# Axial attention with MLP on one core: scores in quads of heads on 64-row tiles, MLP's first product as 128 channels plus a 64-channel tail

## The edit

Scores: both `kbd8` and `kbd4` hold four heads (a quad) with one mask of four columns. Quads 0 and 1 are products of 64 rows each, in rows 0 to 63 and 64 to 127 of the array, quad 2 one of 64 rows in rows 64 to 127. Each writes 4 heads x sequence columns, quad 0 into bank S0 and quads 1 and 2 into bank S0 + 1. Time attention had one bank for each token tile; now all tiles share the one area, so scores wait for the subtraction of the tile before. ScalarE's half of the spreading (`spread_rest`) is gone, and GpSimd spreads 4 blocks instead of 8 for a time group.

MLP's first product: 128 channels, then the other 64 as a tail. Each token tile has its own output bank and is a product of 128 columns; the tails of the two tiles stand in the two halves of the rows, the tail weights twice in SBUF. The bias is added in the gelu, which becomes six activations of 2 x 128 columns instead of three of 512, and there are two parts (4 and 2 blocks) instead of three, with the second one moved behind the value product. The layer norm's scaling ahead of it is three activations instead of two. Scales of this norm and the bias are loaded once at the start, by seven small transfers of their own. The core of the diff:

```diff
-        w1 = sb("w1", [P, 2, FFW])
+        w1 = sb("w1", [P, FFW])
+        w1_tail = sb("w1_tail", [P, FFW])
+        b1 = sb("b1", [P, LAYERS, MT])
...
-        gains = sb("gains", [P, 6, LAYERS, 2])
+        gains = sb("gains", [P, 4, LAYERS, 2])
+        gains2 = sb("gains2", [P, 2, LAYERS, 2])
...
+        def tail(t):
+            return slice((GT - 1 - t) * TAIL, (GT - t) * TAIL)
+        def tail_from(t):
+            return TAIL if t == 0 else P
...
             def load_mlp_weights(l):
-                sp.dma_start(w1[0:CH, :, :], chunks("W1", l, 0, FFW)).then_inc(s_wm, 16)
-                sp.dma_start(w1[CH:CH + 1, 0, :], w["b1"][bass.ds(l, 1), :]).then_inc(s_wm, 16)
+                sp.dma_start(w1[:, :], w["W1"][bass.ds(l, 1), 0:P, :].rearrange("o p n -> p (o n)")).then_inc(s_wm, 16)
+                for t in range(GT):
+                    sp.dma_start(w1_tail[tail(t), :], w["W1"][bass.ds(l, 1), P:D, :].rearrange("o p n -> p (o n)"))\
+                      .then_inc(s_wm, 16)
...
@@ -448,8 +467,14 @@
                     pe.wait_ge(x_cp["t"], g.n)
                 for c in range(2):
                     for t in range(GT):
-                        mm = pe.transpose(bank(dst, c * GTOK + t * P, c * GTOK + (t + 1) * P)[0:CH, :],
-                                          normal(k, g)[:, t, c * CH:(c + 1) * CH], ident[:, :])
+                        if k != "2":
+                            part, rows = normal(k, g)[:, t, c * CH:(c + 1) * CH], CH
+                        else:
+                            at = t * D + (0 if c == 0 else tail_from(t))
+                            part, rows = xn["2"][0][:, at:at + P], P
+                        mm = pe.transpose(bank(dst, c * GTOK + t * P, c * GTOK + (t + 1) * P)[0:rows, :],
+                                          part, ident[:, :])
                 mm.then_inc(tr_mm[k], 1)
 
             def qkv(g, part):
...
@@ -504,22 +527,22 @@
                 k = g.tile(t)
                 if t == 0:
                     pe.wait_ge(kbd_done, g.att + 1)
-                    if g.kind == "s":
-                        pe.wait_ge(kbd_act, g.N + 1)
                     pe.wait_ge(qk4_cp, g.att + 1)
 
-                if g.kind == "s" or (g.c == 0 and t == 0):
-                    pe.wait_ge(sub_done, k)
-                else:
-                    pe.wait_ge(sub_done, k - 1)
+                pe.wait_ge(sub_done, k)
+                apart(pe)
                 seq = T if g.kind == "t" else L
-                b0 = S0 + t if g.kind == "t" else S0
-                for q, kb, heads, lo in ((q8[g.u], kbd8[g.u], H8, 0), (q4[g.u], kbd4[g.u], H4, H8 * seq)):
+                wide = QUAD * seq
+                for quads in ((0, 1), (2,)):
                     for s in range(P // seq):
                         col = t * P + s * seq
-                        o = bank(b0, lo, lo + heads * seq)[s * seq:(s + 1) * seq, :]
-                        mm = pe.matmul(o.rearrange("p (h k) -> p h k", h=heads), q[:, col:col + seq],
-                                       kb[:, :, col:col + seq], start=True, stop=True)
+                        for j in quads:
+                            q, kb = (q4[g.u], kbd4[g.u]) if j == 2 else (q8[g.u], kbd8[g.u])
+                            rows = slice(0, QROWS) if j == 0 else slice(QROWS, P)
+                            at = (S0 + 1) * BANK + (j - 1) * wide
+                            o = ps[s * seq:(s + 1) * seq, at:at + wide]
+                            mm = pe.matmul(o.rearrange("p (h k) -> p h k", h=QUAD), q[rows, col:col + seq],
+                                           kb[rows, :, col:col + seq], start=True, stop=True)
                 mm.then_inc(s_mm, 1)
 
             def turn_weights(g, t):
@@ -580,22 +603,32 @@
                 mm.then_inc(wo_mm[kind], 1)
 
             def mlp_up(g, j):
                 if j == 0:
                     pe.wait_ge(x_cp["2"], g.N + 1)
                     pe.wait_ge(s_wm, (g.l + 1) * (16 * WM_DMAS))
-                if j == 2:
-                    pe.wait_ge(gelu_done, g.N * 3 + 1)
-                for m in range(2):
-                    for c in range(2):
-                        rows = CH + 1 - c
-                        mm = pe.matmul(bank((Y0, Y1)[j % 2], m * GTOK, (m + 1) * GTOK),
-                                       w1[0:rows, c, (2 * j + m) * P:(2 * j + m + 1) * P], x3[0:rows, c, :],
-                                       start=(c == 0), stop=(c == 1))
+                else:
+                    pe.wait_ge(gelu_done, g.N * UPS + 1)
+                apart(pe)
+                blocks = range(4) if j == 0 else range(4, MT)
+                def hidden(m, t):
+                    return bank((Y0, Y1)[t], m % 4 * P, (m % 4 + 1) * P)
+                for m in blocks:
+                    for t in range(GT):
+                        pe.matmul(hidden(m, t), w1[:, m * P:(m + 1) * P], x3[:, t * P:(t + 1) * P], start=m % 4 == 0,
+                                  stop=False, skip_group_check=True)
+                for m in blocks:
+                    for t in range(GT):
+                        mm = pe.matmul(hidden(m, t), w1_tail[tail(t), m * P:(m + 1) * P], x3[tail(t), GTOK:GTOK + P],
+                                       start=False, stop=True, skip_group_check=True)
                 mm.then_inc(w1_mm, 1)
 
             def mlp_down(g):
-                pe.wait_ge(gelu_done, g.N * 3 + 3)
+                pe.wait_ge(gelu_done, g.N * UPS + UPS)
                 for t in range(GT):
                     for m in range(MT):
                         mm = pe.matmul(bank(Y1, t * D, (t + 1) * D), gt[:, m, t * P:(t + 1) * P], w2[:, m, :],
@@ -639,13 +672,12 @@
                     qkv(s.new, 2)
                 if s.mlp:
                     mlp_up(s.mlp, 0)
-                    mlp_up(s.mlp, 1)
-                if s.mlp:
-                    mlp_up(s.mlp, 2)
                 if s.old_s and not (s.new_s and s.proj):
                     weights_v(s.old, 1)
                 if s.new and not (s.new_t and s.mlp):
                     qkv(s.new, 2)
+                if s.mlp:
+                    mlp_up(s.mlp, 1)
                 for g in s.opening[:1]:
                     turn("t", g, Y1)
                 if s.old_t:
@@ -770,8 +802,8 @@
             def max_sub(g, t):
                 k = g.tile(t)
                 seq = T if g.kind == "t" else L
-                b0 = S0 + t if g.kind == "t" else S0
-                sc = ps[:, b0 * BANK:b0 * BANK + HEADS * seq].rearrange("p (h k) -> p h k", h=HEADS)
+                at = (S0 + 1) * BANK - QUAD * seq
+                sc = ps[:, at:at + HEADS * seq].rearrange("p (h k) -> p h k", h=HEADS)
                 dve.wait_ge(s_mm, k + 1)
                 dve.tensor_reduce(mx[:, :], sc, AX.X, ALU.max).then_inc(max_done, 1)
                 dve.wait_ge(max_done, k + 1)
...
@@ -907,10 +939,19 @@
                 elif k == "2":
 
                     if g.c != 0:
-                        act.wait_ge(w1_mm, g.N * 3)
+                        act.wait_ge(w1_mm, g.N * UPS)
                 else:
                     layer = 0 if g.l is INIT else (g.l + 1) & (LAYERS - 1)
                 apart(act)
+                if k == "2":
+                    for rows, lo, hi, into, c in ((slice(0, P), 0, GTOK, 0, 0), (tail(0), GTOK, GTOK + P, GTOK, 1),
+                                                  (tail(1), GTOK + P, 2 * GTOK, GTOK, 1)):
+                        scale, offset = (gains2[rows, j, bass.ds(layer, 1), c:c + 1].rearrange("p o c -> p (o c)")
+                                         for j in range(2))
+                        ins = act.activation(x3[rows, into:into + hi - lo], bank(src, lo, hi)[rows, :], ACT.Identity,
+                                             scale=scale, bias=offset)
+                    ins.then_inc(x_cp[k], 1)
+                    return
                 for c in range(2):
                     pin = bank(src, c * GTOK, (c + 1) * GTOK)[0:CH, :]
                     scale, offset = (gains[0:CH, arr + j, bass.ds(layer, 1), c:c + 1].rearrange("p o c -> p (o c)")
@@ -922,7 +963,7 @@
                             .rearrange("p b l t -> p (b l) t")
                         pin = pin.rearrange("p (t l) -> p l t", t=TPG)
                     else:
-                        dst = (xs if k == "s" else x3)[0:CH, c, :]
+                        dst = xs[0:CH, c, :]
                     ins = act.activation(dst, pin, ACT.Identity, scale=scale, bias=offset)
                 ins.then_inc(x_cp[k], 1)
 
@@ -936,19 +977,13 @@
                 act.activation(q8[g.u][:, :], bank(X1, 0, GTOK), ACT.Copy, scale=QSCALE)
                 act.copy(k8[:, :], bank(X1, GTOK, 2 * GTOK)).then_inc(qk8_cp, 1)
 
-            def spread_rest(g):
-                for j in range(H8 // 2, H8):
-                    ins = act.activation(kbd8[g.u][:, j, :], bank(X1, GTOK, 2 * GTOK), ACT.Copy, scale=mask8[:, j:j + 1])
-                ins.then_inc(kbd_act, 1)
             def qk4_copy(g):
 
```

(108 more changed lines are left out.)

## The program it belongs to

```python
def _axial_attn(x, Wq, Wk, Wv, Wo, bo, mode):        # 12 heads of 16
    q, k, v = ((x @ W).reshape(b, t, l, 12, 16) for W in (Wq, Wk, Wv))
    if mode == 'time':
        logits = jnp.einsum('btlhd,bTlhd->blhtT', q, k) * 0.25
        a = jnp.einsum('blhtT,bTlhd->btlhd', softmax(logits), v)
    else:
        logits = jnp.einsum('btlhd,btLhd->bthlL', q, k) * 0.25
        a = jnp.einsum('bthlL,btLhd->btlhd', softmax(logits), v)
    return a.reshape(b, t, l, 192) @ Wo + bo

def block(h, p):
    h = h + _axial_attn(_layer_norm(h, lts, ltb), ..., 'time')
    h = h + _axial_attn(_layer_norm(h, lss, lsb), ..., 'space')
    x = _layer_norm(h, l2s, l2b)
    return h + jax.nn.gelu(x @ w1 + bb1, approximate=True) @ w2 + b2   # w1 192 x 768, w2 768 x 192

out = x + four_blocks(_gn(x, G=32))
```

## The kernel as it stood

| | us |
|---|---|
| median of 3 runs (lowest, highest) | 2204.52 (2202.45, 2206.83) |
| profiled execution, its span | 2201.7 |
| TensorE busy | 2062.6 (94%) |
| VectorE busy | 1466.7 (67%) |
| ScalarE busy | 1350.4 (61%) |
| GpSimd busy | 712.4 (32%) |
| chain that ended last | PE 66%, issue 12%, POOL 11%, DVE 6%, ACT 4%, DMA 1% |

### Its profile

How to read it: one execution, slowest core, us unless ns; L and a number is a source line. 1 busy time by engine, 2 the same in 40 slices (tenths; PEclk the granted TensorE clock), 3 DMA queues, 4 the chain that set the end, 5 groups by cost and what they waited for, 6 DMA issues and landing times.

```text
span 2201.7 us, 50947 instructions
## 1 busy us (share of the span) xinstructions
PE 2062.6 (94%) x17472; PEld 1621.4 (74%) x17472; DVE 1466.7 (67%) x3240; ACT 1350.4 (61%) x3014; POOL 712.4 (32%) x1189
## 2 busy tenths in 40 slices
PE   6799999999999899999999899999999986999997
PEld 3576678888766677888776668888777665787876
DVE  4799765565579966566468985656647994656552
ACT  2455767667555576766755567676755554676662
POOL 5565222222246422222235622222224641212211
PEclk8899999999999999999999999999999998999998
DMA  2110000000020000000002100000002002000100
GB/s 66 36 45 26 16 20 7 7 11 5 8 57 21 23 20 11 7 7 11 5 14 55 29 16 16 11 7 7 8 9 55 22 23 69 8 7 11 39 12 11
DMA packets 54186, 46.17 MB, mean 21 GB/s; under 512 B 6684, under 2 KB 53284, under 8 KB 54056
## 3 DMA queue, kind: packets, MB, share of 16 engines
q1 hardware_dynamic: 53864, 44.47, 7.2%
q0 software_dynamic: 192, 0.02, 0.1%
HBM read 16.16 MB, written 3.15 MB: 9 GB/s over the span
## 4 chain that ended last, share of the span: by engine, by line
PE 66%; issue 12%; POOL 11%; DVE 6%; ACT 4%; DMA 1%; POOLq 0%; DVEq 0%; ACTq 0%; SPq 0%
PE ps L592 14%; PE ps L601 12%; PE ps L521 9%; POOL kbd L1137 8%; PE ps L578 7%; PE ps L472 6%; PE ps L451 4%; PE ps L531 3%; PE ps L498 3%; PE ps L560 3%; PE ps L482 3%; POOL p L1145 2%; DVE ptt L815 1%; ACT kbd L950 1%; PE ps L419 1%
## 5 line engine op out<-in xcount | busy, mean ns | idle before, releaser
L789 DVE TENSOR_REDUCE sm<-p 128x12 f32<-128x384 f32 (+1 forms) x256 | 192.4, 751 | 441.9 <-ACT p L976 438.0
L1137 POOL TENSOR_SCALAR kbd<-k,mask 128x256 f32<-128x256 f32 x768 | 355.6, 481 | 12.3 <-ACT k L937 12.2
L592 PE MATMUL ps<-x,w 97*128 97x256 f32 (+1 forms) x1536 | 350.3, 383 | 8.3 <-ACT gt L1008 6.0
L521 PE MATMUL ps<-kbd,q 128*32 128x256 f32 (+3 forms) x3072 | 308.1, 394 | 42.0 <-POOL kbd L1137 21.7
L592 PEld LDWEIGHTS ps<-x,w 97*128 97x128 f32 (+1 forms) x1536 | 288.3, 191 | 59.9 <-ACT gt L1008 9.6
L976 ACT ACTIVATE p<-p 128x384 f32<-128x384 f32 (+1 forms) x256 | 175.2, 684 | 208.0 <-DVE p L781 206.5
L815 DVE STREAM_TRANSPOSE ptt<-p 32x384 f32<-32x384 f32 x512 | 290.9, 568 | 6.5 <-POOL p L1145 1.0
L521 PEld LDWEIGHTS ps<-kbd,q 128*32 128x32 f32 (+1 forms) x3072 | 118.0, 120 | 214.1 <-issue 163.0
L601 PE MATMUL ps<-w,gt 128*128 128x192 f32 x1536 | 266.3, 330 | 1.3 <-ACT gt L1008 0.7
L601 PEld LDWEIGHTS ps<-w,gt 128*128 128x128 f32 x1536 | 248.1, 190 | 13.6 <-ACT gt L1008 13.0
L1125 POOL TENSOR_TENSOR rstd_t<-ve_t,mhalf 128x2 f32<-128x2 f32 x64 | 44.9, 702 | 571.8 <-DVE ve_t L736 571.8
(11 more groups left out here) (93 smaller groups left out, 3467.3 us busy)
## 6 DMA issues: line engine op xcount, KB each, us to landing
stage<-xt_all SPq DMA_DIRECT2D x64, 192.0 KB, 2.6
stage<-ot_all SPq DMA_DIRECT2D x64, 192.0 KB, 2.6
w<-in_L_conv_W SPq DMA_DIRECT2D x8, 576.0 KB
h<-in_x SPq DMA_DIRECT2D x8, 384.0 KB, 7.3
xt_all<-in_x SPq DMA_DIRECT2D x1, 3072.0 KB, 15.0
out<-h SPq DMA_DIRECT2D x16, 192.0 KB, 2.0
wv_t<-in_L_conv_Wv_t SPq DMA_DIRECT2D x4, 144.0 KB, 2.5
wv_s<-in_L_conv_Wv_s SPq DMA_DIRECT2D x4, 144.0 KB
```

The costliest lines, as they stand in the source:

```text
L521: mm = pe.matmul(o.rearrange("p (h k) -> p h k", h=heads), q[:, col:col + seq], kb[:, :, col:col + seq], start=True, stop=True)
L592: mm = pe.matmul(bank((Y0, Y1)[j % 2], m * GTOK, (m + 1) * GTOK), w1[0:rows, c, (2 * j + m) * P:(2 * j + m + 1) * P], x3[0:rows, c, :], st ...
L789: dve.tensor_reduce(sm[:, :], pr[g.u][t][:, 0:HEADS * seq].rearrange("p (h k) -> p h k", h=HEADS), AX.X, ALU.add).then_inc(sum_done, 1)
L1137: ins = pool.tensor_scalar(kbd8[g.u][:, j, :], k8[:, :], mask8[:, j:j + 1], 0.0, ALU.mult, ALU.add)
```

## Expected

TensorE was taken to bound the kernel where the change acts. The terms 61 + 20 + 45 - 20 + 5 - 2 = 109 us, taken from 2204.5, gave 2095 us, with a range from 2035 to 2150.

## Measured

New time over old: 1.067, so slower.

The changed kernel takes 2352.21 us (2338.39 to 2357.03, 4 runs) against 2203.97 us of before in the same comparison: 1.067 times as long, 95% interval 1.063 to 1.070. It is 148 us slower, not 109 us faster. The profiled execution spans 2336.6 us.

A forecast was written before the change was run, and what follows sets the result against it.

The forecast's parts named there:

- the term for the new wait: MLP steps: four gelus of 1.5 us against 1.3 us of value products, last copies ahead; 20 us lost over 64.
- The gain of the first product: MLP's first product: three quarters of the columns streamed, at most 83 us less over 64 groups; 45 us counted.
- The doubt: MLP's first product: if tail weight loads do not overlap between row halves, it takes 5.28 us and gains nothing.
- The scores in space attention: Space tiles: quads 0 and 1 share one pass, 1.45 us falls to 0.97; 61 us saved over 128 tiles.
- The scores in time attention: Time tiles: 0.86 us falls to 0.65; 27 us over 128 tiles, 20 of them on the path.
- The stated way to a slower kernel: Serial tail loads; copies, gelus, second part and shared scores hold TensorE 1.5 us a step: 2220 us, chance of slower 0.05.

## Afterwards

### Why the prediction was wrong

**The main cause.** The change lets the first MLP product fill both PSUM banks before the first gelu may start, and its second part wait until the gelus have emptied both. Between them stand a table load of 1.28 us and four gelus of 1.58 us on ScalarE, and only 1.30 us of value products cover them on TensorE. So TensorE stands still for 1.62 us in each MLP step, and 0.43 us more before the second product; the waits of the first product for the gelu rose from 6.0 to 113.5 us. On a kernel that had only the change of the scores (2145.67 us), this hand-over put onto the old MLP products made it 2298.48 us. That is 153 of the 207 us that lie between the scores alone and the whole change (2352.21 us). The other 54 us come with the new form of the MLP.

**The step that failed: the term for the new wait.** The prediction set four gelus of 1.5 us against 1.3 us of cover and counted 0.3 us a step for them and for the copies of the last queries and keys ahead of them, 20 us in all. The copies cost nothing: they ended 0.72 us before the table load began, and ScalarE waited for the product in between. What the term left out is the table load. Before, the load stood between ScalarE's previous work and the wait for the product, began 0.38 us after the first product did and ended before the gelu could start. The change adds a no-operation that takes the wait, and in the trace the load follows 0.03 us behind it: ScalarE sat idle for 0.72 us and loaded afterwards. No run took the no-operation out alone. Taking both loads of a step out (Identity for the gelu) cut the stall from 1.62 to 0.35 us and the time from 2352 to 2224 us. Starting the load early, by a gelu of one element ahead of the wait, cut the stall to 1.14 us and the time to 2292 us. The term should have been 1.62 + 0.43 = 2.05 us a step, or 131 us, instead of 20; over the run TensorE's two waits for the gelus rose from 6.7 to 141.7 us. The Trainium skill says, in ScalarE: Activation LUTs, "What ACT_TABLE_LOAD costs", that such a load takes about 1283 ns; the trace agrees, with 1.28 us. The same section adds about 1380 ns of drain to it, which the trace doesn't show here: the load starts 0.02 us behind the activation before it in the run with the early load.

**A second cost that was not in the sum: the clock.** Before, the granted clock held at 2.4 GHz through 300 to 600 us, with TensorE busy 295.75 of 300 us. After, with a stall of 1.62 us in each step, it fell to 1.2 GHz five times in this stretch, mostly for about 3.4 us and each time right behind the wait for the gelus. Where a fall reached the second product, at 318 us, its 24 records took 5.07 instead of 4.17 us. Over the run the unchanged second products were busy 284.2 us instead of 266.3. In the run that started the table load early the stall was 1.14 us, and the clock held through the same stretch with no product changed. That these falls come with the longer stall is shown; what exactly in a step releases one isn't. At the ends of the layers the clock fell in that run too, and its mean over the run was 0.963, against 0.955 with the change and 0.977 before.

**The gain of the first product was overrated.** It was put at 45 us, from 83 us if the tails ran fully side by side. The 48 records take 4.94 us against 5.20 us before, 0.26 us a step, or 17 us. The doubt was about the tails, and these were quick: 24 records in 1.79 us, 0.075 us each. It is the full products of 128 columns that are dear, 24 records in 3.15 us, 0.131 us each, more than the 0.11 us read off the transpositions. The Trainium skill says, in TensorE: Matmul & The Clock Gate, "LDWEIGHTS (loading the stationary operand)", that a load's time goes by its columns, 128 / 1.2 = 107 ns for 128 columns, however many rows it has. On the rows the trace agrees: a load with 64 rows lasts 0.188 us and one with 128 rows 0.192 us; the 107 ns themselves don't show in it. By this figure of the Trainium skill the tails' loads one behind the other would take an estimated 24 x 107 ns = 2.6 us; the trace's 1.79 us is less, which fits loads in the two row halves that overlap.

**What came with the new form was not in the sum.** Against the same hand-over on the old products, TensorE's waits in a step are longer with the new form: 1.62 against 1.24 us and 0.43 against 0.31 us for the gelus (six activations instead of three), and 0.26 us for the scaled input, which is three activations instead of two (1.50 against 1.01 us). A step takes 25.16 against 24.19 us, a part of it by the falls of the clock, and the kernel 2352.21 against 2298.48 us, though the product itself is shorter. No run changed these one by one.

**The scores in space attention were right.** 61 us were predicted for 128 tiles. A tile takes 1.02 instead of 1.45 us, 55 us in all, and the scores alone made the kernel 58 us faster, 2145.67 against 2203.35 us.

**The scores in time attention were not.** 20 us were counted on TensorE's path. A tile did fall from 0.86 to 0.67 us, but in time steps VectorE is busy 9.57 of 10 us. The stretches between two layers' MLP steps went from 181.8 to 180.1, from 181.5 to 178.5 and from 175.6 to 174.0 us, 6 us over the three of them. TensorE's wait for GpSimd's keys became a wait for VectorE's transposed weights.

**The stated way to a slower kernel** named the chain of last copies, four gelus and the second part with a stall of 1.5 us a step, and gave 2220 us. The size is close to the measured 1.62 us, but by luck: the table load, most of it, isn't in that chain. Its other half, tail loads one after another, didn't come. It fell short by 132 us, for it kept 81 us of gains where the scores gave 58, and left out the second wait of 0.43 us and the clock; it got a chance of 0.05.

What is left open is how the difference at the ends of the layers, where a step takes 25.8 us instead of 21.6 us, splits between waits and clock, and what the new MLP products would give with a hand-over of one bank at a time, which no run tried.

### What to carry to other kernels

When a change merges the stages of a double-buffered hand-over, write down the whole round trip: last record of the producer, table load, every activation, signal back, against the work that the producer has left to do in between; here one part in each bank hid it, and both banks in one part didn't. Look where the table load stands relative to the wait: here a wait that moved from the activation to an instruction ahead of it came with 1.28 us on the path. And split a change into its halves before judging it: here the scores alone are 2.6% faster, and the MLP turned that into 6.7% slower.

### What the runs showed of the hardware

TensorE's stalls cost more than their length here. With waits of 1.62, 0.43 and 0.26 us in each 25 us the granted clock fell for about 3.4 us every second to fourth step (mean 0.97 from 300 to 600 us). With 1.14 us in place of the 1.62 us it held through this stretch (1.00), and with 1.24 us in the run with the old products it fell only in the last steps of the layer (0.99).

A table load began while the product that its gelu waited for still ran, where the wait stood on the gelu (1022.62 us, with the product running from 1022.24 us). Where a no-operation ahead of it took the wait, it began only when the product was done. Products of 64 rows with 128 weight columns and 128 moving ones, alternating between the two row halves and with a bank for each half, took 0.075 us a record, against 0.131 us with all 128 rows.
